# Loading, splitting and summing the first four tiles of a gated MLP chunk by chunk of the contraction

## The chip, the core and the metric

The kernel runs on one core of one Trainium2 chip. The metric is the device time of one execution in microseconds (us). Engines are named as the profile does: PE (matrix products), ACT (activations and casts), DVE and POOL (elementwise work), SP (issues most transfers). PE's two clock levels here are 2.4 GHz (granted clock 1.00) and 1.2 GHz (0.50).

## What is computed

Eight batches, each with its own expert `e`: a two-layer MLP with gelu, a residual, a layer norm, and then a rotation of neighbouring columns by two angles per batch.

```python
h = gelu(einsum('bsh,bhi->bsi', x, Wi[e]) + bi[e])        # x (8, 512, 512), Wi (8 experts, 512, 2048)
r = einsum('bsi,bih->bsh', h, Wo[e]) + bo[e] + x          # Wo (8, 2048, 512)
y = (r - mean(r)) * rsqrt(var(r) + 1e-12) * gamma[e] + beta[e]
out[..., 0:2] = x0*cos(theta) + x1*sin(theta), -x0*sin(theta) + x1*cos(theta)   # of y, groups of four
out[..., 2:4] = x2*cos(phi) + x3*sin(phi), -x2*sin(phi) + x3*cos(phi)
```

## The kernel before

The 2048 inner columns of a batch are cut into 16 tiles of 128. In device memory a tile is 128 partitions x 1024 floats: 512 columns of Wi (four chunks of the contraction, 128 columns each) and then 512 of Wo. Four tiles fit in the ring `w_raw`. Every fp32 operand is split into a high and a low part: ACT casts raw to high (`high_x`, `high_w`), DVE subtracts to get low (`low_x`, `low_w`), and PE adds three products for each pair (`three_products`).

PE's work on a tile is `sum_hidden` (4 chunks x 3 matmuls into `h_bank`) and, after ACT's gelu and the split of `hidden`, `add_tile` (4 row blocks x 3 matmuls into `row_bank`). `add_tile` runs LAG = 2 tiles behind, so PE's order in a batch is sum 0, sum 1, sum 2, add 0, sum 3, add 1, sum 4, add 2, and so on. Each engine's order is written out by hand, and semaphores tie the engines.

The order of the ring: `w_split` counts tiles whose low part is done. SP loads tile t + 4 into the slot of tile t once `w_split` has passed t + 1 (`load_batch`). ACT may overwrite `w_high` of that slot only when `tile_used` says that `add_tile` t is done (`high_ahead`). After the load that follows `w_split` 5, SP also issues the batch's `x_residual` and `param`; when both have landed POOL runs `add_bias` (four adds, L637) and `make_tables`.

The start of the first batch is special. The first two tiles' Wi and Wo halves come in loads of their own (`load_part`, 256 KB each), so that PE can begin when tile 0's Wi half and chunk 0 of x are split; tiles 2 and 3 come whole. SP issues, in this order: Wi of tile 0, chunks 2 and 3 of x, the biases, Wi of tile 1, Wo of tiles 0 and 1, tiles 2 and 3, the angles. ACT's queue issues chunks 0 and 1 of x (256 KB each). Until then PE runs 14 warm-up matmuls on zeros.

Of the kernel before, what the change touches and what calls it, by code (L numbers as in the profile page):

```python
# [1 line left out]

# [30 lines left out]
P = 128  # L33
LN_EPS = 1e-12
RING = 4
WARM_UPS = 14
LAG = 2


def build(nc, xT, x_rows, experts, angles, weights, biases, params, out):  # L40
# [10 lines left out]
    with ExitStack() as ctx:  # L51
# [63 lines left out]
        residual_landed = sem("residual_landed")  # L115
        param_landed = sem("param_landed")

        wi_landed = [sem(f"wi_landed{t}") for t in range(LAG)]
# [42 lines left out]
        def copy_of(b):  # L161

            return int(isinstance(b, int) and b == BATCHES - 1)

        def is_first(n):

            return isinstance(n, int) and n == 0
# [7 lines left out]
        def _(sp):  # L175
# [35 lines left out]
            sp.wait_ge(expert_landed, 16)  # L211
            e_first = expert_of(0)

            def load_part(t, part, landed):
                sp.dma_start(w_raw[:, t, part], weights[e_first, t][:, part]).then_inc(landed, 16)
# [12 lines left out]
            load_batch(0)  # L228
            with sp.Fori(1, BATCHES - 1) as b:
# [14 lines left out]
        def _(pe):  # L244
# [7 lines left out]
            def sum_hidden(b, t, slot):  # L252

                if is_first(b) and isinstance(t, int) and t < LAG:
                    pe.wait_ge(wi_split, t + 1)
                else:
                    pe.wait_ge(w_split, TILES * b + t + 1)
# [8 lines left out]
                mm.then_inc(hidden_summed, 1)  # L268

            def add_share(slot, s, first, last):  # L270

# [5 lines left out]
            def add_tile(b, t, slot, first=False):  # L277

                pe.wait_ge(h_split, TILES * b + t + 1)
                if is_first(b) and isinstance(t, int) and t < LAG:  # L280
# [57 lines left out]
        def _(act):  # L338
# [38 lines left out]
            def batch(b, last=False):  # L377
                e = act.value_load(expert[0:1, bass.ds(b, 1)], min_val=0, max_val=E - 1)
                for t in range(RING):

                    if t < LAG:
# [22 lines left out]
                    act.wait_ge(tile_used, EARLY * b + EARLY)  # L404
                    high_w(b + 1, 0, 1)

            def high_part(t, part, landed, ready):
                act.wait_ge(landed, 16)
                act.copy(w_high[:, t, part], w_raw[:, t, part]).then_inc(ready, 1)
# [7 lines left out]
            high_x(0, range(1))  # L417
            high_part(0, slice(0, WI), wi_landed[0], wi_high_ready)
            high_x(0, range(1, KC))
            for t in range(1, LAG):  # L420
                high_part(t, slice(0, WI), wi_landed[t], wi_high_ready)
            for t in range(LAG):
                high_part(t, slice(WI, TILE_W), w_landed[t], w_high_ready)
            act.wait_ge(expert_landed, 16)
            act.wait_ge(bias_landed, 16)
            batch(0)
# [20 lines left out]
        def _(dve):  # L447
# [95 lines left out]
            def batch(b, former, last=False):  # L543
# [4 lines left out]
                for group in range(GROUPS):  # L548
                    for j in range(RING):
                        t = group * RING + j  # L550
                        if t < LAG:
                            low_w(b, t + LAG, (j + LAG) % RING)
                        low_h(b, t, j)
                        if LAG <= t < EARLY:
                            low_w(b, t + LAG, (j + LAG) % RING)
# [7 lines left out]
                    low_x(b + 1)  # L563
                    low_w(b + 1, 1, 1)

            def low_part(t, part, high_ready, split):
                dve.wait_ge(high_ready, t + 1)
                dve.tensor_tensor(w_low[:, t, part], w_raw[:, t, part], as_f32(w_high[:, t, part]),  # L568
                                  ALU.subtract).then_inc(split, 1)

            dve.memset(zeros[:], 0.0).then_inc(zeros_ready, 1)
            low_x(0, range(1))
            low_part(0, slice(0, WI), wi_high_ready, wi_split)
            low_x(0, range(1, KC))
            for t in range(1, LAG):
                low_part(t, slice(0, WI), wi_high_ready, wi_split)
            for t in range(LAG):
                low_part(t, slice(WI, TILE_W), w_high_ready, w_split)

            batch(0, None)  # L580
            with dve.Fori(1, BATCHES - 1) as b:
# [160 lines left out]
```

## Time and profile before

| | us |
|---|---|
| median of 3 runs | 724.72 |
| lowest, highest | 724.67, 726.45 |
| span of the profiled execution, first to last instruction | 724.4 |
| PE busy in it | 705.5 (97%) |
| DVE, ACT, POOL busy | 439.5, 328.0, 165.0 |

The device time of the profiled execution isn't given apart from its span, so the 0.3 us between the span and the median of the runs stands for what lies around it. Matmuls overlap in the pipeline, so the start-to-start distance of two is what each costs, and not its own duration.

### The profile page before, as it was taken

The page shows a single profiled execution, that of the slowest core. Times are in us where ns is not written, and L with a number is a line of the kernel's source. Part 1 is how long each engine was busy: PE and PEld are TensorE (multiplying, and loading weights), DVE is VectorE, ACT ScalarE, POOL GpSimd, SP SyncE. Part 2 cuts the span into 40 slices and gives each one's busy share as a digit, 9 for nine tenths or more (in the row PEclk, how much of TensorE's full clock was granted, in tenths as well). Part 3 has the DMA queues.
Part 4 walks back from the last instruction along what each step waited for, and adds up shares of the span by engine and source line. Part 5 has one row for each costly group of instructions (what it writes and reads, how often), then busy time and mean ns, then how long its engine had stood idle before and what let it go on. Part 6 is the DMA issues. An engine that isn't in the chain of part 4 may idle for free.

```text
span 724.4 us, 9277 instructions
## 1 busy us (share of the span) xinstructions
PE 705.5 (97%) x3086; PEld 579.1 (80%) x3086; DVE 439.5 (61%) x550; ACT 328.0 (45%) x432; POOL 165.0 (23%) x188
## 2 busy tenths in 40 slices
PE   7999999999999999999999999999999999999993
PEld 4888888788887888878888788887888878888882
DVE  4443374746856478465775648656585665845658
ACT  5544454344444454434454444543454444544342
POOL 0160010302303042030410304112041310504506
PEclk9999999999999999999999999999999999999997
DMA  7534235253253433534244352544336353353201
GB/s 261 192 112 150 88 117 203 99 168 125 87 206 124 162 101 109 210 101 163 98 167 156 117 168 91 203 140 121 130 102 226 101 163 112 106 220 111 72 15 58
DMA packets 28752, 98.83 MB, mean 136 GB/s; under 512 B 3522, under 2 KB 3650, under 8 KB 27714
## 3 DMA queue, kind: packets, MB, share of 16 engines
q1 hardware_dynamic: 26210, 90.79, 37.5%
q0 software_dynamic: 2240, 7.34, 2.6%
q10 hardware_dynamic: 288, 0.52, 0.2%
q8 instruction: 7, 0.11, 0.1%
q14 instruction: 7, 0.06, 0.0%
HBM read 90.25 MB, written 8.39 MB: 136 GB/s over the span
## 4 chain that ended last, share of the span: by engine, by line
PE 91%; DVE 6%; ACT 1%; issue 1%; DMA 1%; SPq 0%; DVEq 0%
PE h_bank L248 16%; PE h_bank L249 15%; PE h_bank L250 15%; PE row_bank L249 15%; PE row_bank L250 15%; PE row_bank L248 15%; DVE w_low L461 4%; ACT w_high L348 1%; DMA w_raw<-weights_dram 1%; DVE stats L479 0%; DVE rows L473 0%; DVE turned_rows L590 0%; DMA expert<-experts_dram 0%; DVE result L506 0%; DVE w_low L568 0%
## 5 line engine op out<-in xcount | busy, mean ns | idle before, releaser
L461 DVE TENSOR_TENSOR w_low<-w_raw,w_high 128x1024 fp32r<-128x1024 f32 x126 | 177.4, 1408 | 152.2 <-ACT w_high L348 151.7
L248 PE MATMUL h_bank<-x_high,w_high 128*128 128x512 f32 x512 | 200.8, 392 | 5.6 <-DVE w_low L461 3.1
L348 ACT CAST w_high<-w_raw 128x1024 fp32r<-128x1024 f32 x126 | 132.6, 1052 | 160.4 <-PE row_bank L250 159.5
L249 PE MATMUL h_bank<-x_low,w_high 128*128 128x512 f32 x512 | 199.9, 390 | 0.0
L250 PE MATMUL h_bank<-x_high,w_low 128*128 128x512 f32 x512 | 199.7, 390 | 0.0
L248 PE MATMUL row_bank<-w_high,h_high 128*128 128x512 f32 x512 | 199.2, 389 | 0.0
L249 PE MATMUL row_bank<-w_low,h_high 128*128 128x512 f32 x512 | 199.2, 389 | 0.0
L250 PE MATMUL row_bank<-w_high,h_low 128*128 128x512 f32 x512 | 199.2, 389 | 0.0
L353 ACT ACTIVATE hidden<-h_bank,bias 128x512 f32<-128x512 f32 x128 | 88.2, 689 | 206.9 <-PE h_bank L250 206.8
L466 DVE TENSOR_TENSOR h_low<-hidden,h_high 128x512 fp32r<-128x512 f32 x128 | 90.5, 707 | 115.9 <-ACT h_high L356 114.9
L248 PEld LDWEIGHTS h_bank<-x_high,w_high 128*128 128x128 f32 x512 | 96.5, 188 | 28.7 <-DVE w_low L461 5.6
L250 PEld LDWEIGHTS h_bank<-x_high,w_low 128*128 128x128 f32 x512 | 96.5, 189 | 20.2
L249 PEld LDWEIGHTS h_bank<-x_low,w_high 128*128 128x128 f32 x512 | 96.6, 189 | 19.8
L248 PEld LDWEIGHTS row_bank<-w_high,h_high 128*128 128x128 f32 x512 | 96.1, 188 | 20.0
L250 PEld LDWEIGHTS row_bank<-w_high,h_low 128*128 128x128 f32 x512 | 96.1, 188 | 19.9
L249 PEld LDWEIGHTS row_bank<-w_low,h_high 128*128 128x128 f32 x512 | 96.1, 188 | 19.9
L356 ACT CAST h_high<-hidden 128x512 fp32r<-128x512 f32 x128 | 79.4, 621 | 4.1
L630 POOL DMA_DIRECT2D out_dram<-result x28 | 16.8, 598 | 264.9 <-DVE result L506 264.9
L621 POOL TENSOR_TENSOR var_eps<-moments,epsilon 128x1 f32<-128x1 f32 x32 | 13.5, 421 | 252.7 <-DVE moments L482 252.7
L637 POOL TENSOR_TENSOR x_residual<-x_residual,param 128x512 f32<-128x512 f32 x32 | 41.9, 1341 | 4.1 <-DMA param<-params_dram 4.0
L455 DVE TENSOR_TENSOR x_low<-x_raw,x_high 128x512 fp32r<-128x512 f32 x32 | 38.0, 1245 | 3.7 <-ACT x_high L343 3.7
L499 DVE TENSOR_TENSOR direct<-direct,crossed 128x256 f32<-128x256 f32 x58 | 22.8, 435 | 0.0
(47 smaller groups left out, 255.9 us busy)
## 6 DMA issues: line engine op xcount, KB each, us to landing
w_raw<-weights_dram SPq DMA_DIRECT2D x126, 512.0 KB, 3.4
x_residual<-x_rows_dram SPq DMA_DIRECT2D x8, 1024.0 KB, 5.9
x_raw<-xT_dram SPq DMA_DIRECT2D x30, 256.0 KB, 4.8
out_dram<-result POOLq DMA_DIRECT2D x28, 256.0 KB, 2.4
param<-params_dram SPq DMA_DIRECT2D x8, 768.0 KB, 7.9
w_raw<-weights_dram SPq DMA_DIRECT2D x4, 256.0 KB, 5.1
out_dram<-result SPq DMA_DIRECT2D x4, 256.0 KB, 2.0
x_raw<-xT_dram ACTq DMA_DIRECT2D x2, 256.0 KB, 3.6
```

The source lines that it names most:

```text
L248: pe.matmul(bank, s_high, m_high, start=first, stop=False)
L249: pe.matmul(bank, s_high, m_low, start=False, stop=False)
L250: return pe.matmul(bank, s_low, m_high, start=False, stop=last)
L348: act.copy(w_high[:, slot, :], w_raw[:, slot, :]).then_inc(w_high_ready, 1)
L353: act.activation(hidden[:, slot, :], h_bank[:, slot, :], ACT.Gelu, bias=bias[:, bass.ds(TILES * e + t, 1)]).then_inc(hidden_ready, 1)
L356: act.copy(h_high[:, slot, :], hidden[:, slot, :]).then_inc(h_high_ready, 1)
L455: dve.tensor_tensor(x_low[:, k, :], x_raw[:, k, :], as_f32(x_high[:, k, :]), ALU.subtract).then_inc(x_split, 1)
L461: dve.tensor_tensor(w_low[:, slot, :], w_raw[:, slot, :], as_f32(w_high[:, slot, :]), ALU.subtract).then_inc(w_split, 1)
L466: dve.tensor_tensor(h_low[:, slot, :], hidden[:, slot, :], as_f32(h_high[:, slot, :]), ALU.subtract).then_inc(h_split, 1)
L499: op = dve.tensor_tensor(pairs(direct[:])[:, :, i], pairs(direct[:])[:, :, i], pairs(crossed[:])[:, :, 1 - i], ALU.add)
L630: pool.dma_start(out[b, s], result[:, s, :]).then_inc(stored, 16)
L637: op = pool.tensor_tensor(x_residual[:, s, :], x_residual[:, s, :], param[:, 2, :], ALU.add)
```

## The change

The first four tiles are no longer loaded tile by tile. One load now brings one chunk of the contraction of all four tiles' Wi halves: 128 partitions x 4 tiles x 128 columns, again 256 KB, in runs of 128 floats where a Wi half before was a run of 512. ACT casts and DVE subtracts such a chunk in one instruction. PE sums chunks 0 and 1 of all four tiles first, then chunks 2 and 3 tile by tile; only then comes `add_tile` 0. The Wo halves of all four tiles come as loads of their own behind the chunks, and ACT and DVE split them between the gelus, as `out_order` says. Two warm-ups are gone. From tile 4 on the code is as it was.

```diff
-WARM_UPS = 14
+WARM_UPS = 12
...
+        out_order = ((0,), (1, 2), (3,), ())
...
-            load_part(0, slice(0, WI), wi_landed[0])
-            for k in range(KC // 2, KC):
-                sp.dma_start(x_raw[:, k, :], xT[0][:, k, :]).then_inc(x_landed[k], 16)
-            sp.dma_start(bias[:], biases).then_inc(bias_landed, 16)
-            for t in range(1, LAG):
-                load_part(t, slice(0, WI), wi_landed[t])
-            for t in range(LAG):
-                load_part(t, slice(WI, TILE_W), w_landed[t])
-            for slot in range(LAG, RING):
-                load_tile(e_first, slot, slot)
+            def load_chunk(k):
...
+                cols = slice(k * P, (k + 1) * P)
+                sp.dma_start(w_raw[:, :, cols],
+                             weights[e_first, :RING][:, :, cols].rearrange("t p c -> p t c")) \
+                    .then_inc(wi_landed[k], 16)
...
+            load_chunk(0)
+            load_chunk(1)
+            load_x(2)
+            load_chunk(2)
+            load_x(3)
+            load_chunk(3)
+            sp.dma_start(bias[:], biases).then_inc(bias_landed, 16)
+            for t in range(RING):
+                sp.dma_start(w_raw[:, t, WI:], weights[e_first, t][:, WI:]).then_inc(w_landed[t], 16)
...
+            def first_group():
...
+                for k in range(KC // 2):
+                    pe.wait_ge(x_split, k + 1)
+                    pe.wait_ge(wi_split, k + 1)
+                    for t in range(RING):
+                        chunk(k, t)
+                for t in range(RING):
+                    for k in range(KC // 2, KC):
+                        if t == 0:
+                            pe.wait_ge(x_split, k + 1)
+                            pe.wait_ge(wi_split, k + 1)
+                        mm = chunk(k, t)
+                    mm.then_inc(hidden_summed, 1)
...
             def batch(b, last=False):
-                for t in range(LAG):
-                    sum_hidden(b, t, t)
+                if is_first(b):
+                    first_group()
+                else:
+                    for t in range(LAG):
+                        sum_hidden(b, t, t)
                 for t in range(LAG, RING):
-                    sum_hidden(b, t, t)
+                    if not is_first(b):
+                        sum_hidden(b, t, t)
                     add_tile(b, t - LAG, t - LAG, first=(t == LAG))
...
+            def high_w_in(k):
+                act.wait_ge(wi_landed[k], 16)
+                cols = slice(k * P, (k + 1) * P)
+                act.copy(w_high[:, :, cols], w_raw[:, :, cols]).then_inc(wi_high_ready, 1)
```

On SP, the first load of weights and what follows it, before (the raw ring is `w_raw`, the sizes are partitions x elements):

```order
L215 DMA w_raw<-weights_dram 128x512
L219 DMA x_raw<-xT_dram 128x512 x2
L220 DMA bias<-biases_dram 128x128
L215 ISA
L215 DMA w_raw<-weights_dram 128x512
```

and now:

```order
L202 DMA w_raw<-weights_dram 128x4x128
L202 ISA
L202 DMA w_raw<-weights_dram 128x4x128
L207 DMA x_raw<-xT_dram 128x512
L202 ISA
```

The first load is still of weights and of 256 KB, in a 128x4x128 shape; a second chunk has moved ahead of x's chunk 2.

On ACT, from the first cast of a whole tile (tile 2) to the cast of tile 4, before:

```order
L348 CAST w_high<-w_raw 128x1024 [waits w_landed2]
L353 ISA [waits hidden_summed]
L353 ACTIVATE hidden<-h_bank,bias 128x512
L356 CAST h_high<-hidden 128x512 [waits hidden_ready]
L348 CAST w_high<-w_raw 128x1024 [waits w_landed3]
L353 ISA [waits hidden_summed]
L353 ACTIVATE hidden<-h_bank,bias 128x512
L356 CAST h_high<-hidden 128x512 [waits hidden_ready]
L353 ISA [waits hidden_summed]
L353 ACTIVATE hidden<-h_bank,bias 128x512
L356 CAST h_high<-hidden 128x512 [waits hidden_ready]
L348 CAST w_high<-w_raw 128x1024 [waits w_landed0,tile_used]
```

and now, from the first gelu to the cast of tile 4, the first one of 128x1024:

```order
L366 ACTIVATE hidden<-h_bank,bias 128x512
L369 CAST h_high<-hidden 128x512 [waits hidden_ready]
L430 CAST w_high<-w_raw 128x512 [waits w_landed1]
L430 CAST w_high<-w_raw 128x512 [waits w_landed2]
L366 ISA [waits hidden_summed]
L366 ACTIVATE hidden<-h_bank,bias 128x512
L369 CAST h_high<-hidden 128x512 [waits hidden_ready]
L430 CAST w_high<-w_raw 128x512 [waits w_landed3]
L366 ISA [waits hidden_summed]
L366 ACTIVATE hidden<-h_bank,bias 128x512
L369 CAST h_high<-hidden 128x512 [waits hidden_ready]
L361 CAST w_high<-w_raw 128x1024 [waits w_landed0,tile_used]
```

The two casts of whole tiles 2 and 3 are gone from here; two casts of Wo halves stand behind the first gelu and one behind the second. The cast of tile 4 still stands behind the third gelu and still waits for the first `tile_used`, which PE now gives after 48 matmuls of the first layer instead of 36.

On DVE, from the first subtract of a whole tile to that of tile 4, before:

```order
L461 TENSOR_TENSOR w_low<-w_raw,w_high 128x1024 [waits w_high_ready]
L466 TENSOR_TENSOR h_low<-hidden,h_high 128x512 [waits h_high_ready]
L461 TENSOR_TENSOR w_low<-w_raw,w_high 128x1024 [waits w_high_ready]
L466 TENSOR_TENSOR h_low<-hidden,h_high 128x512 [waits h_high_ready] x2
L461 TENSOR_TENSOR w_low<-w_raw,w_high 128x1024 [waits w_high_ready]
```

and now:

```order
L593 TENSOR_TENSOR w_low<-w_raw,w_high 128x512 [waits w_high_ready]
L482 TENSOR_TENSOR h_low<-hidden,h_high 128x512 [waits h_high_ready]
L593 TENSOR_TENSOR w_low<-w_raw,w_high 128x512 [waits w_high_ready] x2
L482 TENSOR_TENSOR h_low<-hidden,h_high 128x512 [waits h_high_ready]
L593 TENSOR_TENSOR w_low<-w_raw,w_high 128x512 [waits w_high_ready]
L482 TENSOR_TENSOR h_low<-hidden,h_high 128x512 [waits h_high_ready]
L477 TENSOR_TENSOR w_low<-w_raw,w_high 128x1024 [waits w_high_ready]
```

The subtract of tile 4, on which `w_split` 5 and so SP's loads of `x_residual` and `param` hang, keeps its place behind the third `h_low`; the subtracts ahead of it are of halves.

## Rows read from the trace of the kernel before

**Rows 1.** Page, part 1: busy us, share, instructions.

```profile
PE 705.5 (97%) x3086; PEld 579.1 (80%) x3086; DVE 439.5 (61%) x550; ACT 328.0 (45%) x432; POOL 165.0 (23%) x188
```

**Rows 2.** Waits: engine, line, releaser: total us, times, longest.

```profile
PE h_bank L248 <- DVE w_low L461: 3.1, 6, 0.5
...
PE h_bank L248 <- DVE w_low L568: 2.6, 1, 2.6
```

**Rows 3.** Chain of waits, in time order: start us, us, what.

```profile
3.02 4.88 DMA w_raw<-weights_dram
7.92 0.63 ACT w_high L409
8.57 0.70 DVE w_low L568
9.32 0.79 PE h_bank L248
```

**Rows 4.** Stretches: us, busy (instructions) per engine, granted clock, DMA share, GB/s.

```profile
6.75:9.32 2.57, 0.00 (x0) 0.00 (x1) 0.75 (x2) 1.40 (x3) 0.00 (x0) 1.00 0.84 248
9.32:12.73 3.41, 3.41 (x8) 2.73 (x9) 3.30 (x6) 2.64 (x5) 0.00 (x0) 0.50 1.01 389
10.00:10.50 0.50, 0.50 (x3) 0.40 (x2) 0.50 (x2) 0.40 (x2) 0.00 (x0) 0.50 1.10 373
11.50:12.50 1.00, 1.00 (x4) 0.71 (x4) 0.89 (x3) 0.65 (x2) 0.00 (x0) 0.50 1.00 410
```

**Rows 5.** Page, part 6: loads, KB, median us; last, w_raw until 30 us.

```profile
w_raw<-weights_dram SPq DMA_DIRECT2D x4, 256.0 KB, 5.1
x_raw<-xT_dram ACTq DMA_DIRECT2D x2, 256.0 KB, 3.6
...
DMA to landing us min/median/max: 3.7/4.9/7.1
```

**Rows 6.** Timeline, PE: start us, us, engine, line, operation.

```profile
13.75 0.39 PE L248 MATMUL h_bank<-x_high,w_high 128*128 128x512 f32 x1
...
24.63 0.39 PE L248 MATMUL row_bank<-w_high,h_high 128*128 128x512 f32 x1
...
43.67 0.39 PE L248 MATMUL h_bank<-x_high,w_high 128*128 128x512 f32 x1
```

**Rows 7.** Timeline, ACT, first 30 us: casts and a gelu.

```profile
11.73 0.62 ACT L409 CAST w_high<-w_raw 128x512 fp32r<-128x512 f32 x1 [0.20 <-DMA w_raw<-weights_dram]
...
14.06 0.69 ACT L353 ACTIVATE hidden<-h_bank,bias 128x512 f32<-128x512 f32 x1
...
22.11 1.05 ACT L348 CAST w_high<-w_raw 128x1024 fp32r<-128x1024 f32 x1 [1.28 <-PE row_bank L250]
```

**Rows 8.** Timeline, DVE, first batch: subtracts.

```profile
15.44 0.69 DVE L466 TENSOR_TENSOR h_low<-hidden,h_high 128x512 fp32r<-128x512 f32 x1
...
23.20 1.23 DVE L461 TENSOR_TENSOR w_low<-w_raw,w_high 128x1024 fp32r<-128x1024 f32 x1 [1.64 <-ACT w_high L348]
...
37.19 1.17 DVE L466 TENSOR_TENSOR h_low<-hidden,h_high 128x512 fp32r<-128x512 f32 x1 [1.79 <-ACT h_high L356]
...
39.52 2.31 DVE L461 TENSOR_TENSOR w_low<-w_raw,w_high 128x1024 fp32r<-128x1024 f32 x1 [1.17 <-ACT w_high L348]
```

**Rows 9.** Timelines, SP and POOL, first batch: param load, residual adds.

```profile
26.11 0.33 SPq L194 DMA_DIRECT2D param<-params_dram  x1
...
35.17 5.59 POOL L637 TENSOR_TENSOR x_residual<-x_residual,param 128x512 f32<-128x512 f32 x4 [3.99 <-DMA param<-params_dram]
```

**Rows 10.** Timelines, POOL, DVE, PE, second batch: where PE waits.

```profile
136.11 5.04 POOL L637 TENSOR_TENSOR x_residual<-x_residual,param 128x512 f32<-128x512 f32 x4
...
137.44 4.79 DVE L461 TENSOR_TENSOR w_low<-w_raw,w_high 128x1024 fp32r<-128x1024 f32 x1 [1.64 <-ACT w_high L348]
...
141.37 0.39 PE L250 MATMUL row_bank<-w_high,h_low 128*128 128x512 f32 x1
142.29 0.50 PE L248 MATMUL h_bank<-x_high,w_high 128*128 128x512 f32 x1 [0.53 <-DVE w_low L461]
```

More of the change, by code:

```diff
@@ L116, in build @@
         param_landed = sem("param_landed")
-        wi_landed = [sem(f"wi_landed{t}") for t in range(LAG)]
+        wi_landed = [sem(f"wi_landed{k}") for k in range(KC)]
         expert_landed = sem("expert_landed")
@@ L212, in _, with load_x @@
             e_first = expert_of(0)
-            def load_part(t, part, landed):
-                sp.dma_start(w_raw[:, t, part], weights[e_first, t][:, part]).then_inc(landed, 16)
-            load_part(0, slice(0, WI), wi_landed[0])
-            for k in range(KC // 2, KC):
-                sp.dma_start(x_raw[:, k, :], xT[0][:, k, :]).then_inc(x_landed[k], 16)
-            sp.dma_start(bias[:], biases).then_inc(bias_landed, 16)
-            for t in range(1, LAG):
-                load_part(t, slice(0, WI), wi_landed[t])
-            for t in range(LAG):
-                load_part(t, slice(WI, TILE_W), w_landed[t])
-            for slot in range(LAG, RING):
-                load_tile(e_first, slot, slot)
+            def load_chunk(k):
[3 more added lines that the diff above has]
+                    .then_inc(wi_landed[k], 16)
+            def load_x(k):
+                sp.dma_start(x_raw[:, k, :], xT[0][:, k, :]).then_inc(x_landed[k], 16)
+            load_chunk(0)
[4 more added lines that the diff above has]
+            load_chunk(3)
+            sp.dma_start(bias[:], biases).then_inc(bias_landed, 16)
+            for t in range(RING):
+                sp.dma_start(w_raw[:, t, WI:], weights[e_first, t][:, WI:]).then_inc(w_landed[t], 16)
             sp.dma_start(angle[:], angles.to_broadcast([P, BATCHES * 2])).then_inc(angle_landed, 16)
@@ L252, in sum_hidden @@
             def sum_hidden(b, t, slot):
[L256 to L259, printed above, removed]
+                pe.wait_ge(w_split, TILES * b + t + 1)
                 for k in range(KC):
@@ L268, in sum_hidden, with chunk @@
                 mm.then_inc(hidden_summed, 1)
+            def first_group():
+                def chunk(k, t):
+                    cols = slice(k * P, (k + 1) * P)
+                    return three_products(h_bank[:, t, :], (w_high[:, t, cols], w_low[:, t, cols]),
+                                          (x_high[:, k, :], x_low[:, k, :]), k == 0, k == KC - 1)
+                for k in range(KC // 2):
[10 more added lines that the diff above has]
+                    mm.then_inc(hidden_summed, 1)
             def add_share(slot, s, first, last):
@@ L279, in add_tile @@
                 pe.wait_ge(h_split, TILES * b + t + 1)
-                if is_first(b) and isinstance(t, int) and t < LAG:
+                if is_first(b) and isinstance(t, int) and t < RING:
                     pe.wait_ge(w_split, t + 1)
@@ L379, in batch @@
                 for t in range(RING):
-                    if t < LAG:
+                    if is_first(b):
+                        for ahead in out_order[t]:
+                            high_w_out(ahead)
+                    elif t < LAG:
                         high_ahead(b, 0, t)
@@ L405, in batch, with high_w_out @@
                     high_w(b + 1, 0, 1)
-            def high_part(t, part, landed, ready):
-                act.wait_ge(landed, 16)
-                act.copy(w_high[:, t, part], w_raw[:, t, part]).then_inc(ready, 1)
+            def high_w_in(k):
+                act.wait_ge(wi_landed[k], 16)
+                cols = slice(k * P, (k + 1) * P)
+                act.copy(w_high[:, :, cols], w_raw[:, :, cols]).then_inc(wi_high_ready, 1)
+            def high_w_out(t):
+                act.wait_ge(w_landed[t], 16)
+                act.copy(w_high[:, t, WI:], w_raw[:, t, WI:]).then_inc(w_high_ready, 1)
             for k in range(KC // 2):
@@ L416, in _ @@
             act.activation(table_loader[:], minus_half[:], ACT.Gelu)
[L417 to L423, printed above, removed]
+            for k in range(KC):
+                high_x(0, range(k, k + 1))
+                high_w_in(k)
             act.wait_ge(expert_landed, 16)
@@ L550, in batch @@
                         t = group * RING + j
-                        if t < LAG:
+                        if t < LAG and not is_first(b):
                             low_w(b, t + LAG, (j + LAG) % RING)
+                        if t < RING and is_first(b):
+                            for ahead in out_order[t]:
+                                low_w_out(ahead)
                         low_h(b, t, j)
@@ L564, in batch, with low_w_in, low_w_out @@
                     low_w(b + 1, 1, 1)
[L566 to L569, printed above, removed]
-            dve.memset(zeros[:], 0.0).then_inc(zeros_ready, 1)
[L572 to L578, printed above, removed]
+            def low_w_in(k):
+                dve.wait_ge(wi_high_ready, k + 1)
+                cols = slice(k * P, (k + 1) * P)
+                dve.tensor_tensor(w_low[:, :, cols], w_raw[:, :, cols], as_f32(w_high[:, :, cols]),
+                                  ALU.subtract).then_inc(wi_split, 1)
+            def low_w_out(t):
+                dve.wait_ge(w_high_ready, t + 1)
+                dve.tensor_tensor(w_low[:, t, WI:], w_raw[:, t, WI:], as_f32(w_high[:, t, WI:]),
+                                  ALU.subtract).then_inc(w_split, 1)
+            dve.memset(zeros[:], 0.0).then_inc(zeros_ready, 1)
+            for k in range(KC):
+                low_x(0, range(k, k + 1))
+                low_w_in(k)
             batch(0, None)
```

## Prediction

> **What bounds the kernel now.** I read the shares first: PE is busy for 705.5 of 724.4 us, and no other engine for more than 61% [rows 1]. So only what PE waits for, and what one matmul costs, can move the end. The waits of PE come next, and there are two kinds over the whole span: 2.6 us once on the low part of the first Wi half (L568), and 3.1 us in six waits of 0.5 us on the low part of a whole tile (L461) [rows 2]. The change works on the stretch of the first kind. The chain of waits shows how it comes about: the load of tile 0's Wi half is issued at 3.02 us and takes 4.88 us to land, the cast takes 0.63, the subtract 0.70, and PE starts at 9.32 us [rows 3].
>
> The table of stretches shows what follows. PE does nothing from 6.75, where the warm-ups end, to 9.32, and the granted clock is 1.00 in this time. In the 3.41 us after it the clock is 0.50 (1.2 GHz), just when the real matmuls begin [rows 4]. From then on PE runs without a gap: from the start of tile 1's sum (13.75) to the start of `add_tile` 1 (24.63) there are 48 matmuls in 10.88 us, 0.227 us each [rows 6]. At half the clock the 3.41 us did the work of 1.7 us, so the slow clock costs 1.7 us.
>
> What matters, then: before the change PE doesn't wait for any of the tiles after the first. A finer order of loads cannot remove waits there, because there are none. It can gain only by an earlier first matmul or by a faster clock behind it.
>
> **The first matmul.** It needs chunk 0 of x and 256 KB of weights, before and after: the change swaps the 256 KB of one tile for the 256 KB of a chunk, at the same place in SP's order. ACT casts x's chunk 0 ahead of it, DVE subtracts in the same order, and both then work on 128x512 elements in another arrangement (0.63 and 0.70 us, no row has the four pieces, I take the same). What can move is the landing. The 4.88 us contain little moving of bytes: from 10.0 to 10.5, when halves of tiles in 2-KB runs arrive, the engines move 373 GB/s at a share of 1.10, that is 339 at full share; from 11.5 to 12.5, with whole tiles in 4-KB runs, 410 at about 1.00 [rows 4]. At 339 GB/s the 256 KB take 0.77 us.
>
> The upper bound for 512-byte runs comes from these two rows. With 16 engines a 2-KB run takes 97 ns and a 4-KB run 160 ns, so a run costs 34 ns, and 32 ns for each KB in it. A 512-byte run would then take 50 ns, four of them 200 ns instead of 97, and a chunk 1.6 instead of 0.77 us: 0.8 us later. The lower bound is a gain: the loads of x on ACT's queue, also 256 KB, land in 3.6 us at the median [rows 5], 1.3 us less than the 4.88. Between -1.3 and +0.8 I take 0: same place, same bytes, and most of the 4.88 us are neither the size of the runs nor the bytes.
>
> The Trainium skill ("DMA: Bandwidth & Descriptors", section "Why small descriptors are slow (HBM only)") says that a packet costs about 3 cycles beside one per 32 bytes. By that four 512-byte packets take 76 cycles where one of 2 KB takes 67, which is my estimate of 13% or 0.1 us for a chunk, and the sum would be 0.1 us higher; the rows above, which no page is needed for, allow for more.
>
> **The warm-ups.** Two matmuls fewer are 0.5 us at PE's pace of 0.227, or twice that at the slow level, so PE idles from 5.8 to 6.3 on instead of 6.75, and nothing waits for a warm-up. I cost them at nothing: the clock had already fallen by 9.32 after the shorter idle time [rows 4], so the slow stretch of 3.41 us stands in both kernels. What hides them is the load of 4.88 us; the cover would be gone only if the first matmul could come before 6.75.
>
> **The chunks after the first.** From 7.90 (first landing) to 11.73, when ACT took the Wo half of tile 1 as it landed [rows 7], SP's queue brought five loads of 256 KB and the biases: 0.73 us per 256 KB. With 1.6 for a chunk and 0.73 for an x chunk, chunk 1 lands at 9.5, chunk 2 at 11.8 and chunk 3 at 14.2, and 1.3 us later each is split: 10.8, 13.1 and 15.5. PE wants chunk 1 after 12 matmuls, at 13.75 as tile 1 now, chunk 2 after 24 at 16.5, chunk 3 three matmuls later at 17.1. No wait, with 1.6 us to spare at the tightest. The Wo halves follow until about 17 and are wanted by 21.9.
>
> **The handover to tile 4.** PE now sums four tiles before `add_tile` 0, so the first `tile_used` comes 12 matmuls (2.72 us) later, while sum 4 starts at the same place, the 73rd matmul, at 27.35. Before, ACT cast tile 4 at 22.11 and DVE subtracted from 23.20 for 1.23 us [rows 7, 8]. Shifted by 2.72 the subtract ends at 27.15: 0.2 us before PE wants it, where 2.9 were spare. ACT is free in time: tile 0's sum closes after 30 matmuls at about 18.0, and three gelus (0.69), three casts of `hidden` and three of Wo halves (0.62 each, all in [rows 7]) fill it until 23.8, before the cast at 24.8. So nothing is added here, but any slip shows at once.
>
> **What the handover moves on.** `w_split` 5 comes 2.72 us later too, and behind it on SP stand `x_residual` and `param`, whose landing starts POOL's four adds. Before, `param` was issued at 26.11 and the adds ran from 35.17 for 5.59 us [rows 9]. Now they should run from 37.9 to 43.2 (5.04 us in the second batch) or 43.5. In the second batch such adds start at 136.11, DVE's subtract of a whole tile starts 1.33 us later, takes 4.79 us where it otherwise takes 1.23, and ends 1.08 us after the adds; PE, due at 141.60 (one matmul after 141.37), starts at 142.29 [rows 8, 10]. That is the wait of 0.5 us that occurs six times [rows 2], 0.7 us of lost time. In the first batch the adds came too early for this: the subtract of tile 7 at 39.52 met the last add and took 2.31, without harm, as PE wanted it at 43.67 [rows 6, 8]. Moved to 37.9, the adds begin 1.6 us before this subtract, nearly as in the second batch; it would end at 44.3 to 44.6, 0.6 to 0.9 us too late. The low end is 0: `h_low` at 37.19, which came in amid the adds, took only 1.17 [rows 8]. I take 0.7, since the whole-tile subtract of rows 10 is the nearer row.
>
> The Trainium skill ("SBUF — State Buffer", section "Who interferes with whom") says that the two engines share a port that whoever starts first holds for its whole instruction. By that the subtract waits for one add (about 1.4 us) and ends near 42.2, no wait for PE, and the sum is 0.7 us lower; the 4.79 us of rows 10 are longer than one add and a subtract, the 1.17 of `h_low` fits it.
>
> **Sum.** Span 724.4 + 0 (first matmul) + 0 (clock) + 0 (chunks) + 0 (handover) + 0.7 (subtract of tile 7) = 725.1. The runs' median stands 0.3 above the span, so 725.4.
>
> **Rivals.**
> - *No wait at tile 7.* DVE gets in between two adds, as `h_low` did, or `param` lands at another time: 724.7. This is also what comes out if the change does nothing for time. For it: the 1.17; against: the six equal waits. The rule on the shared port that the Trainium skill gives in "SBUF — State Buffer" ends here too.
> - *The chunk lands early.* At 3.6 us instead of 4.88: 1.3 less, 724.1 (723.4 without the wait).
> - *Early, and the clock stays up.* With PE idle for some 2 us (from about 6 to 8.0) instead of 2.57 the clock may not fall, and the 1.7 us are gained too: 722.4, or 721.7 without the wait. Against it: nothing in the rows shows a clock that held.
> - *Slower: the chunk lands late.* Its runs lie in four tiles, and a load of this time took up to 7.1 us [rows 5]. Landing at 10.1 instead of 7.90 costs 2.2 us: 727.6. It decides, against the wait's 0.7 added, from a landing after 9.4 on. Against it: 0.8 us is all that the run size explains.
> - *The slow clock lasts twice as long*, as PE has idled longer: 1.7 more, 727.1. The runs' spread of 1.8 us (724.67 to 726.45) is of that size, though nothing shows that it is this.
>
> **How the numbers follow.** Forecast 0.38, no wait 0.27, early 0.13, early with the clock up 0.07, late 0.10, slow clock twice 0.05. A measurement of this kernel can tell about 0.3% (2.2 us) from no change: below 722.5 is faster, above 726.9 slower. So faster 0.07, slower 0.14 (late loads from 9.4 on and the second slow stretch), same 0.79. The range 723.2 to 727.2 leaves out the clock that stays up and the late loads. The forecast's own range is 725.0 to 725.6.
>
> **What would show it.** PE's first real matmul at 9.3 (8.0 to 10.1); a granted clock of 0.50 for 3.4 us behind it; no wait of PE on the chunks; the subtract of tile 4 ending just before PE's 73rd matmul; POOL's first adds near 37.9, a subtract of 4 to 5 us in the first batch, and a seventh wait of 0.5 us on it. The forecast is wrong if the first matmul moves by over 1 us, if the clock differs behind it, or if the seventh wait is missing.

## The result, and the profile after

The changed kernel takes 723.64 us at the median of 20 runs (722.89 to 725.29), the kernel before 725.18 in the same comparison (724.51 to 727.38). The ratio is 0.9981 with an interval of 0.9973 to 0.9988: 0.2% faster, 1.5 us, where 0.7 us slower was forecast. The 20 times after fall into two groups, eleven from 722.89 to 723.75 and eight from 724.62 to 725.29, with one at 724.01 between; those before spread over 2.9 us, eighteen up to 726.45 and two near 727.4.

The profiled execution after has a span of 722.3 us, 2.1 less than the 724.4 of before. The page's shares are the same but for PE's 1.7 us less [rows 1]:

```profile
PE 703.8 (97%) x3084; PEld 577.7 (80%) x3084; DVE 439.6 (61%) x552; ACT 328.1 (45%) x434; POOL 166.0 (23%) x188
```

PE's waits over the whole span (engine, line, releaser: us in total, times, longest) show that the six waits on a whole tile's low part are untouched, and only the first wait is shorter [rows 2]:

```profile
PE h_bank L239 <- DVE w_low L477: 3.1, 6, 0.5
PE h_bank L239 <- DVE w_low L588: 1.9, 1, 1.9
```

The chain of waits in time order (start us, us, what) says why: the first chunk lands after 4.01 us and not 4.88, so PE begins at 8.52 and not 9.32 [rows 3]:

```profile
3.00 4.01 DMA w_raw<-weights_dram
7.03 0.63 ACT w_high L426
7.68 0.70 DVE w_low L588
8.52 0.47 PE h_bank L239
```

And the clock does not fall. In the table of stretches (us, then busy and instructions of PE, PEld, DVE, ACT, POOL, then granted clock, DMA share, GB/s) PE idles for 1.93 us and then works at 1.00, where before it idled for 2.57 and had 3.41 us at 0.50 [rows 4]:

```profile
6.59:8.52 1.93, 0.01 (x2) 0.03 (x1) 0.84 (x2) 1.49 (x3) 0.00 (x0) 1.00 0.86 228
8.52:10.90 2.38, 2.38 (x10) 1.95 (x11) 1.40 (x3) 0.94 (x3) 0.00 (x0) 1.00 1.01 303
```

On PE's timeline (start us, us, engine, line, operation) the 25th real matmul and the 73rd, the first of `sum_hidden` 4, stand at 14.08 and 24.96. Before, the 25th came at 16.47 and the 73rd at 27.35 (24.63 and 12 matmuls more) [rows 6]:

```profile
14.08 0.39 PE L239 MATMUL h_bank<-x_high,w_high 128*128 128x512 f32 x1
...
24.96 0.39 PE L239 MATMUL h_bank<-x_high,w_high 128*128 128x512 f32 x1
```

So at the 73rd matmul the profiled execution is 2.39 us ahead: 0.80 from the first matmul, and 1.59 from the nine matmuls that took 3.74 us, most of it at the slow clock, and take 2.15 now. From there PE keeps this lead to its last matmul (712.07 before, 709.70 after); 0.3 us of it goes in what follows, so that the span is 2.1 shorter.

These two executions are not typical ones, and the clock isn't where the 1.5 us come from. Nearly every run has a mean granted clock beside its time. In the profiles of this study a mean of 0.993 to 0.995 goes with a clock that is up from the first matmul on, 0.992 with one stretch of 3.41 us at 0.50, 0.990 with two such stretches. The runs divide by it as follows ("before": the 60 runs taken beside the experiments, as the 20 beside the result have no clock on record; "after": its 20 runs):

| mean granted clock | before: runs, median us | after: runs, median us |
|---|---|---|
| 0.993 to 0.995 | 44, 724.9 | 12, 723.2 |
| 0.991 to 0.992 | 11, 725.9 | 8, 725.0 |
| 0.990 | 5, 728.1 | none |

So the slow stretch that the prediction took for the rule stands in 16 of 60 runs of the kernel before, and in 8 of 20 after. With the clock up in both, the change is worth 1.8 us; the eight runs with a slow stretch bring the median after up from 723.2 to 723.64.

Three more timelines answer to the handover and to what it moves on. ACT's cast and DVE's subtract of tile 4, and further down that of tile 7 [rows 7, 8]:

```profile
22.44 1.05 ACT L361 CAST w_high<-w_raw 128x1024 fp32r<-128x1024 f32 x1 [1.31 <-PE row_bank L241]
```

```profile
23.52 1.23 DVE L477 TENSOR_TENSOR w_low<-w_raw,w_high 128x1024 fp32r<-128x1024 f32 x1 [1.67 <-ACT w_high L361]
...
37.13 2.32 DVE L477 TENSOR_TENSOR w_low<-w_raw,w_high 128x1024 fp32r<-128x1024 f32 x1 [1.16 <-ACT w_high L361]
```

SP's load of the parameters and POOL's adds behind it [rows 9]:

```profile
25.91 0.33 SPq L179 DMA_DIRECT2D param<-params_dram  x1
```

```profile
32.89 5.48 POOL L658 TENSOR_TENSOR x_residual<-x_residual,param 128x512 f32<-128x512 f32 x4 [3.91 <-DMA param<-params_dram]
```

The subtract of tile 4 ends at 24.75, 0.2 us ahead of the 73rd matmul. The adds begin 6.98 us after the parameters are issued, where it took 9.06 before, so they lie as far ahead of tile 7's subtract (4.24 us) as before (4.35), and this takes 2.32 us as before.

### The profile page after: what moved, and what is told of

Read it like the earlier page. It is cut to its first block, busy times and chain, and to the rows that moved or that the text cites. A ratio compares the mean times of both kernels' runs of the same rounds, so it can differ in the third digit from the quotient of the medians.

```text
span 722.3 us, 9286 instructions
## 1 busy us (share of the span) xinstructions
PE 703.8 (97%) x3084; PEld 577.7 (80%) x3084; DVE 439.6 (61%) x552; ACT 328.1 (45%) x434; POOL 166.0 (23%) x188
## 4 chain that ended last, share of the span: by engine, by line
PE 91%; DVE 6%; ACT 1%; issue 1%; DMA 1%; SPq 0%; DVEq 0%
PE h_bank L239 16%; PE h_bank L240 15%; PE h_bank L241 15%; PE row_bank L241 15%; PE row_bank L240 15%; PE row_bank L239 15%; DVE w_low L477 4%; ACT w_high L361 1%; DMA w_raw<-weights_dram 1%; DVE stats L495 0%; DVE rows L489 0%; DVE turned_rows L611 0%; DMA expert<-experts_dram 0%; DVE result L522 0%; DVE w_low L588 0%
## 5 line engine op out<-in xcount | busy, mean ns | idle before, releaser
L477 DVE TENSOR_TENSOR w_low<-w_raw,w_high 128x1024 fp32r<-128x1024 f32 x124 | 175.0, 1411 | 150.0 <-ACT w_high L361 149.2
L361 ACT CAST w_high<-w_raw 128x1024 fp32r<-128x1024 f32 x124 | 130.4, 1052 | 159.2 <-PE row_bank L241 159.0
```

What stands on the lines that cost most here:

```text
L361: act.copy(w_high[:, slot, :], w_raw[:, slot, :]).then_inc(w_high_ready, 1)
L477: dve.tensor_tensor(w_low[:, slot, :], w_raw[:, slot, :], as_f32(w_high[:, slot, :]), ALU.subtract).then_inc(w_split, 1)
```

## The experiments

The changed kernel is called "after", the other one "before". Numbers of matmuls count from PE's first real one. Where a median is given, its runs were taken beside runs of "before" at 725.0 to 725.2.

### Warm-ups: is it the clock?

Four kernels differ from their parent in one number.

```diff
-WARM_UPS = 12      # after
+WARM_UPS = 18      # a18;  a14 has 14
-WARM_UPS = 14      # before
+WARM_UPS = 22      # b22;  b12 has 12
```

> The changed kernel with 18 warm-ups instead of 12, which would end near 7.9 us. Theory 'clock': the changed kernel gains where PE's clock stays at 2.4 GHz between the warm-ups and the first matmul, and it does so in only part of its executions (its 20 times fall into a group near 723.1 and one near 724.9). With PE busy until shortly before the first matmul the clock stays up in all: median 723.1, spread under 1 us, granted clock 1.00 behind the first matmul. Rival 'order': the gain comes from the order of loads and sums, the warm-ups don't matter: median 723.6 with the same two groups.

Measured: 723.22 us (722.82 to 724.00, ten runs, one group), ratio to "before" 0.9975 (0.9966 to 0.9984). The upper group is gone, as the clock theory says.

> The changed kernel with the 14 warm-ups of before: only the chunks, the two warm-ups not taken away. Theory 'clock': two more warm-ups shorten PE's idle time before the first matmul from 1.9 to about 1.5 us, so more executions keep the clock: median 723.2 to 723.6. Rival 'warm-ups': taking two away was itself a gain, so 14 give a later first matmul: median above 724.0.

Measured: 723.40 us (eight of ten up to 723.63, then 724.19 and 725.60), 0.9975 (0.9965 to 0.9986). Taking the two warm-ups away was no gain. The 725.60 has the slow stretch (mean clock 0.992); the 724.19 is the profiled execution and has none.

> The kernel before with 12 warm-ups: only the two warm-ups taken away. Theory 'clock': PE idles 0.4 us longer, the slow stretch stays in nearly all executions: 725.2 to 725.6. Rival 'warm-ups': the gain of the change is in the warm-ups: 723.6.

Measured: 725.41 us (724.55 to 728.12), 1.0009 (0.9998 to 1.0021). No gain either; five of its twelve runs have a mean clock of 0.990 (726.59 to 728.12). In its profile the first matmul comes at 9.71, after 3.6 us of idle time, and the clock is low for two stretches of 3.41 us in a row, from 8.93 to 15.75; the part of it in which PE works (columns as above):

```profile
9.71:15.75 6.04, 6.04 (x14) 4.78 (x15) 4.83 (x7) 4.05 (x7) 0.00 (x0) 0.50 0.86 311
```

> The kernel before with 22 warm-ups instead of 14, which would end near 8.4 us. Theory 'clock': the slow stretch of 3.41 us goes, 1.7 us less for the first matmuls; but at full clock tile 2 is wanted at 14.8 us and its low part was done at 15.4, so PE waits there for some 0.6 us, which the order by chunks avoids: median 724.1 (1.1 less than 725.2). Rival 'order': the clock has little to do with it, 725.2. If clock alone were all, with no wait behind it, 723.5.

Measured: 725.00 us (724.49 to 725.77), 1.0000 (0.9991 to 1.0008), so nothing was gained. The profile has the clock at 1.00 throughout behind the first matmul, and the wait that was expected: PE's waits in the first 85 us, and the 24th and 25th matmul on its timeline.

```profile
PE h_bank L248 <- DVE w_low L568: 1.3, 1, 1.3
PE h_bank L248 <- DVE w_low L461: 0.5, 1, 0.5
```

```profile
14.15 0.39 PE L250 MATMUL h_bank<-x_high,w_low 128*128 128x512 f32 x1
15.02 0.50 PE L248 MATMUL h_bank<-x_high,w_high 128*128 128x512 f32 x1 [0.49 <-DVE w_low L461]
```

PE stands for 0.49 us and loses 0.65 (14.15 to 15.02 is 0.87 where 0.227 is usual). The clock theory alone asked for 723.5, the theory with the wait for 724.1. The wait is there. The median shows no gain at all because most runs of "before" have their clock up already: 44 of 60, at a median of 724.9. What b22 loses is the upper end, 725.77 where the 33 runs of "before" beside it reach 728.18. All runs of b22 and of a18 have a mean clock of 0.993 or more, and they differ by 1.8 us (725.00 and 723.22): this is the change without the clock, apart from the number of warm-ups.

### Both kernels, profiled again

No edit in these four: two more profiled executions of each kernel.

> The kernel before, a second profiled execution. If the slow stretch of the first profile (3.41 us at granted clock 0.50 behind the first matmul) is the rule in it, the clock falls again and PE doesn't wait for tile 2. If its runs are mostly at full clock, the clock stays at 1.00 and PE waits for the low part of tile 2 at its 25th matmul, near 14.6 to 15.0 us; then this wait, and not the clock, is what most runs gain by the change. The first load lands 2.9 to 5.3 us after its issue.

> The kernel before, a third profiled execution, as the second: either the clock falls and the 25th matmul comes at 16 us or later with no wait, or it stays and the 25th comes near 14.6 to 15.0 with a wait for tile 2.

Measured: 724.98 and 727.40 us, spans of 723.3 and 725.7. The two executions differ. In the second profile of "before" the first load lands after 2.91 us, the clock stays up, and PE waits twice after its start: at matmul 7 for x's chunk 2, at 25 for tile 2 (the third row is the wait ahead of the first matmul). PE's waits in the first 85 us and its timeline:

```profile
PE h_bank L248 <- DVE x_low L455: 0.7, 1, 0.7
PE h_bank L248 <- DVE w_low L461: 0.5, 1, 0.5
PE h_bank L248 <- DVE w_low L568: 0.2, 1, 0.2
```

```profile
7.47 0.50 PE L248 MATMUL h_bank<-x_high,w_high 128*128 128x512 f32 x1 [0.19 <-DVE w_low L568]
...
9.78 0.50 PE L248 MATMUL h_bank<-x_high,w_high 128*128 128x512 f32 x1 [0.65 <-DVE x_low L455]
...
13.93 0.39 PE L250 MATMUL h_bank<-x_high,w_low 128*128 128x512 f32 x1
14.85 0.50 PE L248 MATMUL h_bank<-x_high,w_high 128*128 128x512 f32 x1 [0.53 <-DVE w_low L461]
```

It starts 1.3 us ahead of b22 (7.47 against 8.79), and at the 25th matmul 0.2 us of that is left (14.85 against 15.02). In the third profile the load lands after 5.03 us and the clock is low until 15.20, for 14 matmuls:

```profile
9.46:15.20 5.74, 5.74 (x14) 4.49 (x15) 4.66 (x7) 3.75 (x7) 0.00 (x0) 0.50 0.91 335
```

> The changed kernel, a second profiled execution. First load 3.5 to 4.2 us after its issue. Either the clock stays up (25th matmul at 13.5 to 14.1, span near 722.3) or it falls (25th near 15.5, span near 724), as its two groups of times say; PE waits for no chunk in either.

> The changed kernel, a third profiled execution, as the second: one of the two states of the clock, first load 3.5 to 4.2 us after its issue, no wait of PE behind the first matmul until the second batch.

Measured: 725.63 and 725.86 us, spans of 723.9 and 724.1. Both lie above the upper group's 725.29, in a session whose run of "before" took 725.51, and both have a slow stretch. In the first the clock falls 1.1 us after the first matmul, in the second just before it:

```profile
8.57:9.68 1.11, 1.11 (x5) 0.93 (x6) 1.05 (x2) 0.17 (x1) 0.00 (x0) 1.00 0.95 299
9.68:13.09 3.41, 3.41 (x10) 2.63 (x9) 2.20 (x4) 2.47 (x4) 0.00 (x0) 0.50 1.03 357
```

```profile
8.82:12.11 3.29, 3.29 (x8) 2.61 (x9) 2.81 (x5) 2.03 (x4) 0.00 (x0) 0.50 1.04 336
```

PE waits for no chunk in either. All these profiles together (landing: us from the issue of the first load; slow: us at clock 0.50 near the first matmul):

| kernel | lands after | 1st matmul | slow | 25th | 73rd |
|---|---|---|---|---|---|
| before | 4.88 | 9.32 | 3.41 | 16.47 | 27.35 |
| before_2 | 2.91 | 7.47 | 0 | 14.85 | 25.90 |
| before_3 | 5.03 | 9.46 | 6.83 | 17.71 | 28.59 |
| b12 | 5.29 | 9.71 | 6.83 | 18.10 | 28.98 |
| b22 | 4.37 | 8.79 | 0 | 15.02 | 26.04 |
| b22_again | 2.90 | 8.61 | 0 | 14.56 | 25.57 |
| after | 4.01 | 8.52 | 0 | 14.08 | 24.96 |
| after_2 | 4.04 | 8.57 | 3.41 | 15.70 | 26.58 |
| after_3 | 4.31 | 8.82 | 3.41 | 15.93 | 26.81 |
| a14 | 4.16 | 8.67 | 0 | 14.23 | 25.12 |
| a18 | 3.51 | 8.03 | 0 | 13.59 | 24.46 |

Read the 73rd column. With the clock up, the order by tiles stands at 25.6 to 26.0 whether PE begins at 7.47 or at 8.79: the 25th matmul waits for tile 2. The order by chunks stands 16.43 to 16.45 us behind its first matmul in all three of its rows with the clock up, with no wait, at 24.5 to 25.1. So with the clock up the change is worth 0.4 to 1.6 us in these profiles (1.8 at the medians of the runs). With one slow stretch it is 0.5 to 0.8 us (27.35 against 26.58 and 26.81), and two such stretches occurred only in the order by tiles.

### The landing of the first load

The first load of b22 and a18 under other neighbours in SP's queue. In a18_xfirst what follows the first chunk is what follows the first load in "before"; b22_wfirst and b22_wofirst put weights there; in the last two nothing follows until the load has landed; b22_again is b22 unchanged.

```diff
             load_chunk(0)                                  # a18_xfirst
-            load_chunk(1)
             load_x(2)
-            load_chunk(2)
             load_x(3)
-            load_chunk(3)
             sp.dma_start(bias[:], biases).then_inc(bias_landed, 16)
+            load_chunk(1)
+            load_chunk(2)
+            load_chunk(3)
```

```diff
             load_part(0, slice(0, WI), wi_landed[0])       # b22_wfirst; b22_wofirst moves the Wo half of tile 0
+            load_part(1, slice(0, WI), wi_landed[1])
             for k in range(KC // 2, KC):
```

```diff
             load_chunk(0)                                  # a18_alone; b22_alone likewise
+            sp.wait_ge(wi_landed[0], 16)
```

> The changed kernel with 18 warm-ups, and behind the first chunk SP issues what the kernel before issues behind its first load: chunks 2 and 3 of x and the biases, and only then the other chunks. Theory 'load': the first chunk lands earlier because of its own shape (short runs out of four tiles): still 3.5 to 4.2 us after its issue, first matmul at 8.0 to 8.7. Theory 'neighbours': it lands earlier because of what follows it in the queue: 4.4 to 5.3 us, first matmul at 8.8 to 9.7, median 0.8 us or more above 723.2.

Measured: landing after 3.20 us, first matmul at 7.71, median 724.01 us (0.9984, 0.9974 to 0.9994): the landing early, as "load" said (and 0.3 us earlier than its range), the time as a wait makes it. PE's two waits on chunks, where 0.9 us are new, behind the first group of 12 matmuls:

```profile
PE h_bank L239 <- DVE w_low L588: 1.8, 2, 0.9
```

> The kernel before with 22 warm-ups, and behind its first load SP issues the Wi half of tile 1 ahead of chunks 2 and 3 of x. Theory 'load': no earlier landing, 4.4 to 5.3 us after the issue, first matmul at 8.8 to 9.7, median near 725.0. Theory 'neighbours': with weights behind it, as the first chunk has in the changed kernel, it lands in 3.5 to 4.2 us, first matmul at 8.0 to 8.7, and the median comes down by some 0.5 us where PE isn't made to wait for x's chunk 2.

Measured: landing after 3.43 us, first matmul at 7.86, median 725.34 us (1.0002, 0.9990 to 1.0013). Here the landing is early, as "neighbours" said, against the other run. PE started 0.9 us earlier than in b22 and waited 1.1 us for x's chunk 2; the 73rd matmul came at 26.23:

```profile
PE h_bank L248 <- DVE x_low L455: 1.1, 1, 1.1
```

> The kernel before with 22 warm-ups, and the Wo half of tile 0 issued directly behind its Wi half, ahead of x's chunks 2 and 3. Theory 'neighbours': weights behind the first load let it land in 3.2 to 3.9 us, as Wi of tile 1 did (3.42). Theory 'load': 4.4 to 5.3 us, and the 3.42 was chance.

Measured: landing after 3.29 us, first matmul at 7.71, 73rd at 26.36, one run of 725.35 us. Again early, again nothing gained.

> The kernel before with 22 warm-ups; SP issues nothing behind its first load (Wi of tile 0, runs of 2 KB) until that has landed. Theory 'load' (runs of 2 KB out of one tile land late by themselves): still 4.4 to 5.3 us. Theory 'neighbours' (x's chunks behind it hold it up): 3.2 to 3.8 us. The rest of the loads comes later, so PE waits behind the first matmul, and the total says nothing.

> The changed kernel with 18 warm-ups; SP issues nothing behind the first chunk until that has landed. Theory 'load': 3.2 to 4.2 us, and at least 0.5 us less than the other kernel's first load alone. Theory 'neighbours': the same as that within 0.3 us, or some tenths more for its runs of 512 bytes.

Measured: 3.26 and 3.24 us (times of 727.46 and 724.81 us, one run each, with the other loads held back). ACT's cast of the first load begins at almost the same time in both (timeline of ACT in b22_alone and in a18_alone):

```profile
6.30 0.62 ACT L410 CAST w_high<-w_raw 128x512 fp32r<-128x512 f32 x1 [1.44 <-DMA w_raw<-weights_dram]
```

```profile
6.27 0.62 ACT L427 CAST w_high<-w_raw 128x512 fp32r<-128x512 f32 x1 [1.47 <-DMA w_raw<-weights_dram]
```

By itself, in one execution of each, the load takes as long in runs of 512 bytes as in runs of 2 KB, so the 0.8 us that the prediction allowed for the run size isn't there. The Trainium skill ("DMA: Bandwidth & Descriptors", "Why small descriptors are slow (HBM only)") has about 3 cycles of overhead for each packet, from which the prediction estimated 0.1 us; one run of each neither shows nor excludes that.

> The kernel before with 22 warm-ups once more, for a fourth look at the landing of its first load (4.88, 4.35 and 5.27 us so far). If these are the load's own, or its neighbours', it comes in 4.3 to 5.3 us again; if they are chance, it can come in under 4 us as well. With a wait of PE for tile 2 of some 0.5 us, as at first.

Measured: landing after 2.90 us (one run of 724.33 us). The same kernel has had 4.37 and 2.90, so the landing varies by more than any of these edits moves it; with this, neither "load" nor "neighbours" is shown. In this execution the first matmul came no earlier for it, because the warm-ups were in its way: the subtract of the first half ends at 7.26, and the 22 warm-ups reach up to the first matmul at 8.61 (timelines of DVE and PE). Before tile 2 PE lost 0.3 us.

```profile
6.57 0.69 DVE L568 TENSOR_TENSOR w_low<-w_raw,w_high 128x512 fp32r<-128x512 f32 x1 [1.17 <-ACT w_high L409]
```

```profile
7.72 1.24 PE L331 MATMUL h_bank<-zeros 128*128 128x512 bf16 x5
8.61 0.59 PE L248 MATMUL h_bank<-x_high,w_high 128*128 128x512 f32 x1
```

### The term that was added: POOL's adds and the subtract of tile 7

```diff
                     if t == RING + 1:
+                        if is_first(b):
+                            sp.wait_ge(w_split, TILES * b + t + 1)
                         if not is_first(b):
```

> The changed kernel with 18 warm-ups; in the first batch the loads of the residual and of the parameters wait for one more low part (w_split 6 instead of 5), some 3 us more, so that POOL's four adds begin near 35.5 us, about 1.2 us ahead of DVE's subtract of tile 7. Theory 'right mechanism, wrong start': the prediction's seventh wait comes when the adds begin there: a subtract of over 4 us, a wait of PE of 0.5 us or more, and a median 0.7 us above the same kernel without it (723.9 against 723.2). Rival 'one add at most': DVE gets in between two adds, the subtract takes at most 2.6 us, no wait, 723.2.

Measured: the adds begin at 34.94, 2.0 us ahead of the subtract of tile 7, which takes 1.84 us and not over 4. No wait; 723.44 us (722.97 to 724.08), 0.2 above a18, which the spreads don't tell apart. The rival is right: DVE got in between two adds, and the four of them took 6.25 us, where it was 5.48 after (timelines of POOL and DVE). This start is 2.0 us ahead where the prediction had 1.6; b22_again, where the adds began 1.8 us ahead of the subtract of tile 6 (30.76 and 32.52), has 2.31 us for it.

```profile
34.94 6.25 POOL L660 TENSOR_TENSOR x_residual<-x_residual,param 128x512 f32<-128x512 f32 x4 [6.15 <-DMA param<-params_dram]
```

```profile
36.95 1.84 DVE L479 TENSOR_TENSOR w_low<-w_raw,w_high 128x1024 fp32r<-128x1024 f32 x1 [1.64 <-ACT w_high L363]
```

```diff
-                add_bias(b)
+                if former is None:
+                    add_bias(b)
+                else:
+                    add_bias(b, range(SB // 2))
                 if copy_of(b):
                     make_tables(b)
                 if former is not None:
-                    for s in range(SB // 2, SB):
+                    finish_rows(former, SB // 2)
+                    add_bias(b, range(SB // 2, SB))
+                    for s in range(SB // 2 + 1, SB):
                         finish_rows(former, s)
```

> The changed kernel with 18 warm-ups; from the second batch on POOL does its four adds of the residual as two and two, the second pair behind the third block of rows instead of all four behind the second. Theory 'the whole-tile subtract waits for the end of a row of adds': with two adds in a row it ends about 2 us earlier, PE doesn't wait, and the six waits of 0.5 us (0.7 to 0.8 us lost each) go: median 718.5 to 719, against 723.2. Rival 'the six waits have another cause, or move': 722 or more, with the waits elsewhere.

Measured: 718.50 us (718.06 to 719.14, four runs), ratio to "before" 0.9910 (0.9893 to 0.9926), the fastest kernel of the study. The six waits are gone; with two adds in a row the subtract that took 4.79 us takes 2.31, and PE's only wait on a low part is the one at the start (timelines of POOL and DVE in the second batch, PE's waits over the whole span):

```profile
133.79 2.54 POOL L658 TENSOR_TENSOR x_residual<-x_residual,param 128x512 f32<-128x512 f32 x2
```

```profile
135.12 2.31 DVE L477 TENSOR_TENSOR w_low<-w_raw,w_high 128x1024 fp32r<-128x1024 f32 x1 [1.64 <-ACT w_high L361]
```

```profile
PE h_bank L239 <- DVE w_low L588: 1.3, 1, 1.3
```

The Trainium skill ("SBUF — State Buffer", "Who interferes with whom") says that the port that the two share is held for a whole instruction by whoever has it first. The 1.84 us of the first batch fits that; the 4.79 us of the later batches, three adds long, doesn't [rows 10]. Between a18 and a18_split POOL's `finish_rows` also moved by one place; that it is the row of adds that holds the subtract rests on the subtract's end, which lies 1.1 us behind the last add of the row in the profiles of "after" and of a18_split alike.

## Why the prediction was wrong

- **What bounds the start.** "Before the change PE doesn't wait for any of the tiles after the first. A finer order of loads cannot remove waits there, because there are none." This is the step that failed. It was true of the one execution that was profiled, and only because its clock was low: at 0.227 us per matmul from 9.32 on the 25th matmul would have been due at 14.8, and tile 2's low part was done only at 15.36. The slow clock hid a wait that stands in the executions with the clock up (before_2, b22: 0.5 us each), and the order by chunks has none. Tile 2's subtract in the profile that was read (timeline of DVE):

```profile
14.13 1.23 DVE L461 TENSOR_TENSOR w_low<-w_raw,w_high 128x1024 fp32r<-128x1024 f32 x1 [1.06 <-ACT w_high L348]
```

With the clock up the 73rd matmul stands 16.4 us behind the first in the order by chunks and 17.0 to 18.4 in the order by tiles (before_2, b22, b22_again), so that an early start there is lost again, mostly in waits for x's chunk 2 and for tile 2. At the medians of the runs with the clock up, these waits and the start of the first matmul together are worth 1.8 us. The slow clock that hid them stands in 16 of 60 runs.

- **The first matmul.** Taken as unmoved, between -1.3 and +0.8; measured -0.80 in the pair of profiles. In the three profiles of either kernel as it is, the landing was 2.91 to 5.03 us before and 4.01 to 4.31 after. That the change makes the load land earlier is not shown: alone it takes the same 3.2 to 3.3 us, and one kernel gave both 4.37 and 2.90.
- **The clock.** Costed at nothing, as low in both; in the pair of profiles it was up after, which makes 1.59 us of their difference. That is the luck of these two executions: it was low in two of three profiles of either kernel, and by the runs' mean clocks it is up in most runs of both. Its cost at the medians is indeed small (it raises 723.2 to 723.64 after, and 724.9 to about 725.2 before), but because the clock is mostly up, and not because it is low in both. PE was expected to idle from somewhere between 5.8 and 6.3 until 9.32; in the profile after it idled from 6.59 to 8.52, 1.93 us. The rival with the clock up had 0.07 and said 721.7 to 722.4; the lower group is at 723.1.
- **From the span to the time, +0.3.** Wrong. In every run that lists both, the time is 1.7 us above the span (1.66 to 1.76). The 0.3 set the span of one execution beside the median of others; that execution took about 726.1 us by this, 0.9 above the median of 20. With 1.7 the span of 725.1 that the prediction adds up would be a time of 726.8, and all rivals lie 1.4 higher.
- **The two warm-ups.** Costed at nothing, but they matter over the runs: with 12 the order by chunks has a slow stretch in 8 of 20 runs, with 14 in one of ten, with 18 in none of ten.
- **The chunks after the first, and the handover to tile 4.** Right: no wait for a chunk in any profile with SP's order of the change, and the subtract of tile 4 ended 0.2 us ahead of its matmul, as worked out.
- **The subtract of tile 7, +0.7.** Wrong twice. The adds did not move against the subtract, as the parameters landed in 7.0 us and not in 9.1 (why isn't settled; 7.0 to 9.1 in six profiles of the order by tiles, 6.9 to 7.1 in six of the other). And where an experiment moved them near it, DVE got in after one add. Rows 10 were the wrong row; the row of `h_low`, which the prediction named as its low end, was the right one. In its sum the low end of the adds, 37.9 + 5.04, is 42.9 and not 43.2, so the subtract would have ended 0.3 to 0.9 us too late and not 0.6 to 0.9.

What stays open: why the first load takes 2.9 to 5.3 us among others; and why DVE gets in between POOL's adds in the first batch and not in the later ones. The runs also don't tell how the 1.8 us with the clock up divide between the start of the first matmul and the waits behind it; no experiment took the wait for tile 2 alone out of the order by tiles. What speaks for the waits is that an early start gains little in the order by tiles: before_2 began 1.3 us ahead of b22 and had its 73rd matmul 0.14 us ahead.

## What to carry to other kernels

A profile with no wait behind a slow stretch does not show that there is none when the stretch is fast: redo the due times at the full clock before calling a finer order of loads useless. Order the first loads so that each one brings as much work as it takes time (here 12 matmuls for every 512 KB, where the order by tiles needs all of x before the 12 of tile 0 are done), and bridge the wait ahead of the first real matmul with enough warm-ups, but not more than its earliest landing allows. What a load takes in one profile is one draw; take several profiles before a term is built on it, and see where the profiled execution stands among the runs before its stretches are taken for the rule.

## What the runs showed of the hardware

- After PE's idle time the granted clock took one of its two levels from one execution to the next, with the same kernel: with 12 warm-ups in the order by chunks it stayed at 1.00 behind an idle time of 1.93 us and fell in two other executions behind 2.1 and 2.8 us. Over all eighteen profiles it stayed up in the thirteen in which PE idled for 1.93 us or less ahead of the first matmul, and fell in the five in which it idled for 2.1 to 3.6 us. With 18 or 22 warm-ups it was at 1.00 behind the first matmul in all ten profiles that have them.
- The first 256-KB load took 3.2 to 3.3 us with nothing issued behind it, and 2.9 to 5.3 us with other loads behind it.
- Four adds of POOL in a row held one subtract of DVE for 3.6 us beyond its own 1.23 in six batches of each kernel; broken into two and two they hold it for 1.1, and the kernel gains 4.7 us (718.50 against 723.22).
